# One program instead of three blocks: written order on every engine, attention buffers over local ones, q and k transposed together

## The chip, the cores and the metric

One Trainium2 chip, all 8 cores of it. Each core runs the same program on its own data, nothing is exchanged between cores, and the time is that of the slowest core, in device microseconds (us). A core has a TensorE (PE: matmuls, and PEld: its weight loads), a VectorE (DVE), a ScalarE (ACT), a GpSimd (POOL) and a SyncE (SP), which issues all transfers here. Each engine takes its own instructions in order and waits on semaphores for the others.

## The reference

```
x = L0_attn_x                                        # (4, 1024, 256)
x = x + 0.5 * local_ffn(layernorm(x))                # block 1
x = x + attention(layernorm(x))                      # block 2
x = x + 0.5 * local_ffn(layernorm(x))                # block 3, same weights as block 1

def local_ffn(x):                                    # two layers
    for l in range(2):
        q, k, v = split(shift_token(x) @ wqkv[l], 3) # 8 heads of 64
        q, k = rotary_xpos(l2norm(q) * q_scale[l], l2norm(k) * k_scale[l])
        x = x + local_attention(q, k, v) @ wo[l]     # windows of 128: own block and the one before
        h = layernorm(shift_token(x)) * ln_g[l] + ln_b[l]
        a, g = split(h @ w1[l] + b1[l], 2)
        x = x + (a * gelu(g)) @ w2[l] + b2[l]

def attention(x):                                    # 16 heads of 16, causal, over the whole sequence
    q, k = rope(rmsnorm(x @ Wq)), rope(rmsnorm(x @ Wk))
    return softmax(q k^T / 4, causal) (x @ Wv) @ Wo
```

A core holds one sequence (1024 tokens, 8 tiles of 128) and writes one part of it (5 tiles), so block 3 works on tiles 2 to 7 in its first layer and 3 to 7 in its second.

## The kernel before, in words

Three functions are called one after the other: `local_block` (phase ffn1), `attention_block` (attn) and `local_block` again (ffn2). Each allocates its own SBUF and PSUM, hands x over through DRAM (`x_cur`, `x_res`), and ends with `between_iterations` (L100 on): a barrier of all engines, semaphores cleared, a second barrier. The next block's transfers, among them its first weights, are issued after that.

In a local block the unit of work is one tile of one layer, called n: 16 in ffn1, 11 in ffn2 (27 in all, 26 of them with queries). Its stages: H transposes x (and x shifted by one token, which a transfer makes); A1 multiplies by wqkv; on the way to A2, ACT squares, DVE sums and multiplies by the rotary tables, POOL adds (L1143), takes the power -1/2 (AN, L1151) and multiplies q and k by it (L1156); A2 transposes q and k on PE (L644); S computes rough scores on PE (L665) whose row maxima DVE takes (L1029) for the softmax; M transposes the maxima; C computes the scores transposed with the maximum subtracted (L687 to L690) and ACT takes the exponential; PV weighs v; D1 and D2 project by wo; E1, EN, E2 are the second layernorm; FA, FB are w1 with gelu and F2 is w2, for groups of two tiles. All f32 products are made of three fp32r matmuls of high and low parts (L636, L637, L638); ACT writes the high part, DVE or POOL the low one.

For the f32 accuracy of q and k each head is stored twice: POOL writes `qk_twice` with every head's 64 columns double, so that one transpose of 128x128 gives one head twice over, once for the high part and once for the low part on the other 64 partitions:

```
eng.tensor_tensor(qk_twice[:, g], by_cos[:, g, :] ... .to_broadcast([P, H, 2, HD]), inv ..., ALU.mult)
transposes(("qk"[g], n, half), [qk_twice[:, g, h, :, :] for h in range(half * HP, (half + 1) * HP)])
```

The order of the stages on every engine comes from one plan per block: `SCHEDULES` gives each stage a time and each tile a turn, `whole_plan` sorts by the sum, and all engines follow the same sorted list. PSUM has 8 banks: in a local block 4 for `work` (taken in turn), 1 for the rough scores S, 2 for C, 1 for PV. In the attention block: 2 for work, 3 for rough scores, 2 for scores, 1 for the sums.

The attention block works on pairs of tiles, p = 0 to 3; pairs 1 to 3 have queries. Stages: L1, L2 layernorm; N transposes; A1 multiplies by Wq, Wk, Wv; P splits q and k into parts; A2 transposes them (L1509); then rough scores of all heads (L1537) with maxima on DVE (L1853); M; C scores (L1520) with exponentials on ACT (L1697) and PV (L1553); R, D, Y bring the result out; E1, E2 the layernorm for block 3. Rough scores of pair p+1 are written among the C of pair p.

Of the kernel before, what the change touches and what calls it, by code (L numbers as in the profile page):

```python
# [24 lines left out]

class Events:
# [9 lines left out]
    def value(self, name):  # L45

        return self.count[name]

    def wait(self, engine, name):
        if self.has(name):  # L50
            engine.wait_ge(self.semaphore, self.value(name))

class Banks:

    def __init__(self, banks, ready, free, uses):
        self.banks, self.free = banks, free
        self.number = {use: n for n, use in enumerate(uses)}
        self.filled = Events(ready, uses)  # L60

    def of(self, use):
        return self.banks[self.number[use] % len(self.banks)]

    def freed(self, use):

        return self.free[self.number[use] % len(self.banks)]

    def fill(self, engine, use):

        turns = self.number[use] // len(self.banks)
        if turns:
            engine.wait_ge(self.freed(use), turns)
        return self.of(use)

    def has(self, use):
        return use in self.number

    def fills(self, use):

        return self.filled.value(use)

    def turn(self, use):

        return self.number[use] // len(self.banks) + 1

    def wait_filled(self, engine, use):
        self.filled.wait(engine, use)
# [16 lines left out]
def between_iterations(nc, semaphores):  # L105

    runs = []
    for number in sorted(s.num for s in semaphores):
        if runs and runs[-1].stop == number:
            runs[-1] = range(runs[-1].start, number + 1)  # L110
        else:
            runs.append(range(number, number + 1))
    nc.all_engine_barrier()
    for run in runs:
        nc.gpsimd.sem_clear(run)
    nc.all_engine_barrier()

class Constants:

    def __init__(self, nc, ctx, c, edge_mask, edge_keep):
        self.c, self.edge_mask, self.edge_keep = c, edge_mask, edge_keep
        self.step, self.done, self.edge_in = (ctx.enter_context(nc.semaphore(f"consts_{n}")) for n in ("step", "done", "edge_in"))

        self.room = None

    def load(self, sp):
        sp.dma_start(self.c["band_edge"][:, :], self.edge_mask[0]).then_inc(self.edge_in, 16)
        sp.dma_start(self.room, self.edge_mask[1]).then_inc(self.edge_in, 16)  # L130
        sp.dma_start(self.c["edge_keep"][:, :], self.edge_keep).then_inc(self.edge_in, 16)

    def build(self, pool):
        chain = Chain(pool, self.step)
        chain.step(pool.memset(self.c["ident"][:, :], 0.0))
        chain.step(pool.memset(self.c["band"][:, :], 0.0))
        chain.step(pool.memset(self.c["minus_half"][:, :], -0.5))
        chain.wait()

        chain.step(pool.affine_select(out=self.c["ident"][:, :], in_=self.c["ident"][:, :], compare_op=ALU.not_equal,  # L140
                                      fill=1.0, base=0, pattern=[[-1, P]], channel_multiplier=1))
        chain.step(pool.affine_select(out=self.c["band"][:, :], in_=self.c["band"][:, :], compare_op=ALU.is_ge,
                                      fill=MASKED, base=P, pattern=[[-1, 2 * P]], channel_multiplier=1))
        chain.wait()
        chain.step(pool.affine_select(out=self.c["band"][:, :], in_=self.c["band"][:, :], compare_op=ALU.is_ge,
                                      fill=MASKED, base=0, pattern=[[1, 2 * P]], channel_multiplier=-1))

        chain.wait()
        pool.tensor_copy(self.c["ident_bf"][:, :], self.c["ident"][:, :])
        pool.tensor_copy(self.c["ident_r"][:, :], self.c["ident"][0:16, 0:16])  # L150
        pool.tensor_copy(self.c["band_bf"][:, :], self.c["band"][:, :])
        pool.wait_ge(self.edge_in, 16 * 3)
        pool.tensor_copy(self.c["band_edge_T"][:, :], self.room).then_inc(self.done, 1)
        pool.wait_ge(self.done, 1)

    def wait(self, engine):
        engine.wait_ge(self.done, 1)
# [21 lines left out]
def local_block(nc, phase, c, x_cur, w, rope, layers, schedule, x_0=None, x_res=None, result=None,  # L179
                prelude=None, stored=None):  # L180

    _, T, D = x_cur.shape
    L, _, QKV = w["wqkv"].shape
    INNER = QKV // 3
    HD = w["q_scale"].shape[1]
    H = INNER // HD
    HID = w["w2"].shape[1]
    NT = T // P
    KD, KI = D // P, INNER // P

    HF = HID // P
    HT = HID - HF * P
    KH = HF + 1
    FT = 2
    FN = FT * P

    RQ = 3
    HP = H // 2
# [27 lines left out]
    def layer_of(n):  # L236
        return order[n][0]

    def tile_of(n):
        return order[n][1]  # L240
# [1814 lines left out]
```

## Time and profile before

| | us |
|---|---|
| median of three runs | 1205.3 |
| the three runs | 1195.65, 1205.3, 1236.61 |
| span of the profiled execution, slowest core (core 5) | 1233.8 |
| spans of its 8 cores | 1207.4 to 1233.8 |
| busy in that span: PE, DVE, ACT, POOL | 944.6, 675.7, 507.5, 458.4 |
| idle of PE in that span (1233.8 - 944.6) | 289.2 |

The profile shows one execution. Its span of 1233.8 us lies next to the highest of the three runs (1236.61), 2.6% above the median, so sums made on it are brought to the median by the ratio. PE is the busiest engine; its idle time is where the other engines or a transfer set the pace. "PEclk" is the clock granted to TensorE as a share of full speed.

### The profile page before, as it was taken

Reading aid. Unit: us, or ns where it says so; the run is one execution under the profiler, and the core shown is the slowest. Engines: PE = TensorE matmul, PEld = TensorE weight load, DVE = VectorE, ACT = ScalarE, POOL = GpSimd, SP = SyncE. Lnnn points to the kernel's source line nnn. Section 1 sums busy time; section 2 is a strip of 40 time slices with the busy share of each in tenths; the row PEclk is TensorE's granted clock in tenths of the full one; section 3 lists DMA queues with packets and bytes.
Section 4 is the critical chain, followed back from the end, with each engine's and each line's share of the span. In section 5 each row is a group of like instructions: output and inputs, shape, how many; then the busy total and the mean of one; then the engine's idle time right before and its main releaser. Section 6 shows DMA issues by size and latency. Waiting matters only on the chain. (4 is left out here: it accounts for less than half of the span.)

```text
span 1233.8 us, 17215 instructions; the slowest of 8 cores (1207.4 to 1233.8 us)
## 1 busy us (share of the span) xinstructions
PE 944.6 (77%) x6022; PEld 795.1 (64%) x6022; DVE 675.7 (55%) x1888; ACT 507.5 (41%) x912; POOL 458.4 (37%) x529
## 2 busy tenths in 40 slices
PE   2479998899989999652588899981367878677896
PEld 1358887888888898552455555551356768566786
DVE  4756755545667463314688777023366734458542
ACT  2334453534454443211235666751134553335541
POOL 1757553545546520133320200000556412655221
PEclk9667887777888887765678999995677998888998
DMA  6300001000110000014000000007001110001000
GB/s 145 102 13 10 10 8 53 7 12 7 35 41 12 7 10 12 13 57 111 0 1 1 1 2 10 1 27 169 2 23 35 52 50 15 6 27 35 5 19 28
DMA packets 56596, 36.08 MB, mean 29 GB/s; under 512 B 31043, under 2 KB 51904, under 8 KB 56512
## 3 DMA queue, kind: packets, MB, share of 16 engines
q1 hardware_dynamic: 56512, 34.99, 10.6%
q8 instruction: 49, 0.80, 0.3%
q14 instruction: 35, 0.29, 0.1%
HBM read 28.62 MB, written 3.28 MB: 26 GB/s over the span
## 5 line engine op out<-in xcount | busy, mean ns | idle before, releaser
L1180 POOL TENSOR_TENSOR ffn_actT_lo<-ffn_act,ffn_actT_hi 128x256 fp32r<-128x256 f32 (+1 forms) x84 | 57.7, 691 | 167.4 <-ACT ffn_actT_hi L922 166.6
L1143 POOL TENSOR_TENSOR ffn_room<-ffn_room 128x512 f32<-128x512 f32 x53 | 67.6, 1276 | 137.6 <-DVE ffn_room L1012 137.6
L636 PE MATMUL ffn_work_ps<-ffn_hnT_hi,ffn_w_hi 128*128 128x256 f32 (+1 forms) x336 | 104.1, 311 | 10.2 <-issue 9.3
L644 PE MATMUL ffn_work_ps<-ident,ffn_qk_twice 128*128 128x128 f32 x424 | 76.3, 348 | 39.0 <-POOL ffn_qk_twice L1156 38.6
L1156 POOL TENSOR_TENSOR ffn_qk_twice<-ffn_room,ffn_inv 128x1024 f32<-128x1024 f32 x53 | 102.3, 1950 | 2.1
L637 PE MATMUL ffn_work_ps<-ffn_hnT_lo,ffn_w_hi 128*128 128x256 f32 (+1 forms) x336 | 102.6, 306 | 0.0
L638 PE MATMUL ffn_work_ps<-ffn_hnT_hi,ffn_w_lo 128*128 128x256 f32 (+1 forms) x336 | 102.3, 305 | 0.0
L1853 DVE CUSTOM_DVE_ANT_0 attn_s_ps<-attn_s_ps,attn_rough_mask 128x512 f32<-128x512 f32 (+3 forms) x160 | 91.3, 628 | 16.5 <-PE attn_s_ps L1537 16.2
L875 ACT ACTIVATE ffn_probs<-ffn_st_ps 128x512 f32<-128x512 f32 (+1 forms) x108 | 59.4, 558 | 87.9 <-PE ffn_st_ps L690 87.2
L644 PEld LDWEIGHTS ffn_work_ps<-ident,ffn_qk_twice 128*128 128x128 f32 x424 | 65.4, 181 | 46.2 <-POOL ffn_qk_twice L1156 44.8
L1083 DVE SCALAR_TENSOR_TENSOR ffn_act<-ffn_work_ps,ffn_b,ffn_act 128x256 f32<-128x256 f32 (+1 forms) x84 | 38.6, 463 | 94.5 <-PE ffn_work_ps L638 79.2
L636 PE MATMUL ffn_work_ps<-ffn_wqkv_hi,ffn_hT_hi 128*128 128x512 f32 x160 | 75.0, 469 | 19.8 <-DVE ffn_hT_lo L939 16.4
L704 PE MATMUL ffn_o_ps<-ffn_v,ffn_probs 128*128 128x65 f32 x416 | 86.2, 300 | 0.0
L689 PE MATMUL ffn_st_ps<-ffn_qA,ffn_kA 128*128 128x256 f32 (+1 forms) x216 | 82.6, 383 | 0.0
L1520 PE MATMUL attn_st_ps<-attn_qT,attn_kT 128*128 128x256 f32 x288 | 76.3, 347 | 6.2 <-ACT attn_probs L1697 5.4
L665 PE MATMUL ffn_s_ps<-ffn_kA,ffn_qA 128*128 128x256 f32 (+1 forms) x208 | 51.5, 333 | 37.5 <-DVE ffn_top L1029 36.5
L1151 POOL TENSOR_TENSOR ffn_inv<-ffn_inv,minus_half 128x16 f32<-128x16 f32 (+1 forms) x27 | 78.4, 2903 | 2.2
L636 PEld LDWEIGHTS ffn_work_ps<-ffn_hnT_hi,ffn_w_hi 128*128 128x128 f32 x336 | 69.3, 206 | 13.1 <-issue 11.4
L702 PE MATMUL ffn_o_ps<-ffn_v,ffn_probs 128*128 128x65 f32 x368 | 77.6, 297 | 0.0
L1029 DVE CUSTOM_DVE_ANT_0 ffn_s_ps<-ffn_s_ps,band 128x256 f32<-128x256 f32 (+1 forms) x176 | 69.0, 433 | 13.3 <-PE ffn_s_ps L665 13.0
L1520 PEld LDWEIGHTS attn_st_ps<-attn_qT,attn_kT 128*128 128x128 f32 x288 | 52.2, 200 | 30.8 <-ACT attn_probs L1697 18.6
L637 PE MATMUL ffn_work_ps<-ffn_wqkv_lo,ffn_hT_hi 128*128 128x512 f32 x160 | 71.2, 445 | 0.0
(205 smaller groups left out, 2752.4 us busy)
## 6 DMA issues: line engine op xcount, KB each, us to landing
ffn_staged<-in_L_ffn_wqkv SPq DMA_DIRECT2D x16, 384.0 KB, 5.3
ffn_staged<-in_L_ffn_w SPq DMA_DIRECT2D x16, 341.0 KB, 3.2
ffn_rot<-in_rope_local SPq DMA_DIRECT2D x27, 128.0 KB, 3.8
ffn_x_shift<-ffn_x_tok SPq DMA_DIRECT2D x47, 63.5 KB
ffn_staged<-in_L_ffn_wo SPq DMA_DIRECT2D x8, 256.0 KB, 4.5
ffn_staged<-in_L_ffn_w SPq DMA_DIRECT2D x4, 384.0 KB, 3.8
ffn_x_tok<-in_L_attn_x SPq DMA_DIRECT2D x8, 128.0 KB, 3.8
ffn_staged<-in_L_ffn_w SPq DMA_DIRECT2D x4, 256.0 KB, 4.0
```

Source lines behind the costliest of these rows:

```text
L636: eng.matmul(out, ahi, bhi, start=(k == 0), stop=False)
L637: eng.matmul(out, ahi, blo, start=False, stop=False)
L638: last = eng.matmul(out, alo, bhi, start=False, stop=(k == len(parts) - 1))
L644: last = eng.transpose(bank[0:src.shape[1], m * P:(m + 1) * P], src, c["ident"][:, :])
L689: eng.matmul(out3, kA[:, h, a, :], queries(qA, h), start=False, stop=False)
L702: eng.matmul(out[:, m, :], probs[:, (j - 1) % 2, h, P:2 * P], v1[:, of_v(j - 1), h, :], start=True, stop=False)
L704: last = eng.matmul(out[:, m, :], probs[:, j % 2, h, 0:P], v1[:, of_v(j), h, :], start=starts(j), stop=True)
L1029: last = eng.tensor_tensor_reduce(rough, rough, band[:, keys], 1.0, MASKED, ALU.add, ALU.max, top[:, n % 2, h:h + 1])
L1151: chain.step(eng.tensor_tensor(inv[:, n % 2, mine], inv[:, n % 2, mine], c["minus_half"][:, mine], ALU.pow))
L1156: eng.tensor_tensor(qk_twice[:, g], by_cos[:, g, :].rearrange("p (h a d) -> p h a d", a=1, d=HD) .to_broadcast([P, H, 2, HD]), inv[:, n % ...
L1520: last = eng.matmul(bank[:, m * PT:(m + 1) * PT], kT[:, h // 2, j * P:(j + 1) * P], qT[:, h // 2, h % 2, n % 2, :], start=True, stop=not m ...
L1853: last = eng.tensor_tensor_reduce(keys, keys, mask, 1.0, MASKED, ALU.add, ALU.max, to)
```

## The change

- **One program.** The three calls, the barriers and the semaphore clears between them are gone. x stays in SBUF for all three blocks (`x_tok`, and `res` for the residual); `x_cur` and `x_res` in DRAM are gone. Tiles are numbered through: n = 0 to 15 (block 1), 16 to 26 (block 3), and the weights of all blocks are one list of 56 pieces through the same three staging slots.
- **Order.** `SCHEDULES` is gone. `ORDER` is a table with a list of stages for each of SP, PE, ACT, DVE, POOL, written separately, so that the engines no longer follow one list. Stages are finer: A1 by q, k, v; A2 by half of the heads; C by pair of heads; F by chunk; Z by tile; U, CC, PP (attention) by head and by pair of keys. `WORK_BANKS` names the bank of every use of `work`.
- **PSUM.** 5 banks for `work`, 2 for scores, 1 for sums, all through. The rough scores S and U now go to the 5 work banks, not to 1 (local) or 3 (attention) of their own.
- **SBUF.** The attention's large buffers lie on the local ones: `kT`, `qT` on qA, qB, kA, kB, hnT, actT; its weights on wqkv; mask, a_o_tok on w1; `a_probs`, `a_v1` on probs, v1. So their first writers wait for the last readers of block 1, and back again for block 3. The mask of the rough scores (stage AR) is loaded after the last F of block 1.
- **q and k together.** POOL writes q and k of a head side by side, and one transpose gives both: 8 per tile, not 16. ACT then makes three copies of 64 partitions (q, k, and q's high part a second time), where it made two of 128.
- **Moved between engines.** The layernorm EN and the affine part of E2 go from DVE to ACT, with one more copy on ACT; POOL computes the shift for it. The v of attention is written by ACT directly (POOL copied it). The two halves of the rotary sine product are one instruction.

```diff
-        local_block(nc, "ffn1", c, x_cur, ffn, a["rope_local"], ...)
-        attention_block(nc, "attn", c, a["L0_attn_x"], x_cur, x_res, ...)
-        local_block(nc, "ffn2", c, x_cur, ffn, a["rope_local"], ...)
+    todo = {engine: order_of(engine) for engine in ("SP", "PE", "ACT", "DVE", "POOL")}
...
-        work_ps = [pb(f"work_ps{n}", [P, 512]) for n in range(4)]
-        s_ps = pb("s_ps", [P, 2, 2 * P])
+        work_ps = [pb(f"work_ps{n}", [P, 512]) for n in range(N_WORK)]
...
-                            for g in normed(n):
-                                eng.wait_ge(qk_done.semaphore, qk_done.value((n, g)))
-                                for half in range(2):
-                                    transposes(("qk"[g], n, half), [
-                                        qk_twice[:, g, h, :, :].rearrange("p a d -> p (a d)")
-                                        for h in range(half * HP, (half + 1) * HP)])
+                        transposes(("qk", n, half), [qk[:, n % 2, h, :, :].rearrange("p a d -> p (a d)")
+                                                     for h in range(half * HP, (half + 1) * HP)])
...
-                            for g in normed(n):
-                                for half in range(2):
-                                    high(("qk"[g], n, half))
+                        for g in normed(n):
+                            eng.activation((qA, kA)[g][0:HD, heads, n % RQ, :], view[g * HD:(g + 1) * HD], ACT.Copy)\
+                               .then_inc(hi_sem, 1)
+                        if full(n):
+                            eng.wait_ge(hi_sem, hi_done.value(("q", n, half)))
+                            eng.activation(qA[HD:P, heads, n % RQ, :], qA[0:HD, heads, n % RQ, :].bitcast(F32), ACT.Copy)\
+                               .then_inc(hi_sem, 1)
...
+                    if stage == "AR":
+                        sp.wait_ge(work_ready, work.fills(*((x, last_group[1], m) for x in "ga" for m in range(KH))))
+                        load(rough_mask_in, rough_mask[:, :, :], a["rough_mask"].rearrange("m p k -> p m k"))
```

The list of PE in `ORDER` where block 3 begins (CC and PP are the attention of pair 3, H and A1 of tiles 16 and 17 are block 3):

```
"... PP.3.0.2.0 CC.3.0.3.2~3 PP.3.0.2.1 H.16 CC.3.1.0.0 H.17 "
"A1.16.1 CC.3.1.0.1~2 PP.3.0.3.0~1 A1.17.0 CC.3.1.0.3 ...
```

**First place: PE from block 1 to the attention.** Before, PE's instructions around the end of ffn1 (`actT` is the last w2 product, the branches are the ends of blocks):

```order
L636 MATMUL ffn_work_ps<-ffn_w_hi,ffn_actT_hi 128x256
L637 MATMUL ffn_work_ps<-ffn_w_lo,ffn_actT_hi 128x256
L638 MATMUL ffn_work_ps<-ffn_w_hi,ffn_actT_lo 128x256
L499 UNCONDITIONAL_BRANCH
L1496 UNCONDITIONAL_BRANCH
L1509 MATMUL attn_work_ps<-ident,attn_h_tok 128x128 x4
L1501 MATMUL attn_work_ps<-attn_wqk_hi,attn_hT_hi 128x256
```

Now, around the end of the last w1 product of block 1 (`hnT` is w1; `wqk` is the attention's projection of pair 2, `kT,qT` its first rough scores, `qk_parts` its transposes, `actT` the last w2 product of block 1):

```order
L841 MATMUL work_ps<-hnT_hi,w_hi 42x256
L842 MATMUL work_ps<-hnT_lo,w_hi 42x256
L843 MATMUL work_ps<-hnT_hi,w_lo 42x256
L841 MATMUL work_ps<-wqk_hi,hT_hi 128x512
L842 MATMUL work_ps<-wqk_lo,hT_hi 128x512
L843 MATMUL work_ps<-wqk_hi,hT_lo 128x512
L841 MATMUL work_ps<-wqk_hi,hT_hi 128x512
L842 MATMUL work_ps<-wqk_lo,hT_hi 128x512
L843 MATMUL work_ps<-wqk_hi,hT_lo 128x512
L1005 MATMUL work_ps<-kT,qT 128x384 x16
L849 MATMUL work_ps<-ident,qk_parts 128x128 x16
L841 MATMUL work_ps<-w_hi,actT_hi 128x256
```

The projections of pairs 0 to 2 and the first rough scores stand ahead of block 1's last w2 product; before, everything of the attention stood behind it and the barrier.

**Second place: PE from the attention to block 3.** Before (`wo` is the attention's last product):

```order
L1503 MATMUL attn_work_ps<-attn_wo_hi,attn_oT_lo 128x256
L1456 UNCONDITIONAL_BRANCH
L631 UNCONDITIONAL_BRANCH
L644 MATMUL ffn_work_ps<-ident,ffn_x_tok 128x128
L644 MATMUL ffn_work_ps<-ident,ffn_x_shift 128x128
L636 MATMUL ffn_work_ps<-ffn_wqkv_hi,ffn_hT_hi 128x512
```

Now, a quarter of the way through the scores of pair 3 (`st_ps`, `o_ps`: scores and sums of the attention; `x_tok`, `wqkv`: H and A1 of block 3):

```order
L1048 MATMUL o_ps<-a_probs,a_v 17x256 x4
L849 MATMUL work_ps<-ident,x_tok 128x128
L849 MATMUL work_ps<-ident,x_shift 128x128
L1025 MATMUL st_ps<-qT,kT 128x256 x2
L849 MATMUL work_ps<-ident,x_tok 128x128
L849 MATMUL work_ps<-ident,x_shift 128x128
L841 MATMUL work_ps<-wqkv_hi,hT_hi 128x512
L842 MATMUL work_ps<-wqkv_lo,hT_hi 128x512
```

H of tiles 16 and 17 and parts of their A1 stand inside the attention's last pair.

**Third place: ACT in the steady part of block 1.** Before, the copies of one tile's q and k (`qA`, `kA`) and what follows:

```order
L883 ACTIVATE ffn_qB<-ffn_work_ps 8x8x128
L822 ACTIVATE ffn_qA<-ffn_work_ps 128x4x128 x2
L822 ACTIVATE ffn_kA<-ffn_work_ps 128x4x128 x2
L822 ACTIVATE ffn_oT_hi<-ffn_work_ps 128x512
L849 ACTIVATE ffn_v<-ffn_work_ps 128x8x64
L858 ACTIVATE ffn_qk_twice<-ffn_work_ps 128x512 x2
```

Now, at such a place (`hn` is the layernorm that DVE made before):

```order
L1195 ACTIVATE hn<-x_shift,shift_by,rstd 128x128
L1235 ACTIVATE actT_hi<-act 128x256
L1149 ACTIVATE qA<-work_ps 64x4x128
L1149 ACTIVATE kA<-work_ps 64x4x128
L1153 ACTIVATE qA<-qA 64x4x128
L1224 ACTIVATE act<-work_ps,b 128x256
L1149 ACTIVATE qA<-work_ps 64x4x128
L1149 ACTIVATE kA<-work_ps 64x4x128
L1153 ACTIVATE qA<-qA 64x4x128
L1235 ACTIVATE actT_hi<-act 128x256
L1224 ACTIVATE act<-work_ps,b 128x256
L1176 ACT_TABLE_LOAD
```

Each half of the heads has three copies, and gelu (`act`) and exponential (`probs`) stand in closer turns; the table loads are 36 in the whole program, where they were 26.

## Rows read from the trace of the kernel before

**Rows 1.** Stretches of core 5: length, busy us (and instructions) per engine, clock, DMA.
```profile
0.00:100.00 100.00, 48.13 (x196) 38.25 (x196) 57.99 (x134) 30.47 (x49) 52.93 (x68) 0.76 0.33 81
100.00:500.00 400.00, 370.10 (x2360) 339.66 (x2360) 232.70 (x645) 177.81 (x321) 188.13 (x210) 0.79 0.06 17
500.00:535.00 35.00, 23.00 (x149) 21.21 (x147) 10.62 (x29) 8.67 (x21) 7.54 (x13) 0.72 0.03 10
535.00:622.00 87.00, 36.24 (x150) 30.56 (x151) 41.36 (x130) 16.81 (x31) 33.08 (x39) 0.60 0.22 59
622.00:766.00 144.00, 126.53 (x841) 81.12 (x840) 118.46 (x397) 81.43 (x139) 15.03 (x17) 0.93 0.00 1
766.00:826.00 60.00, 55.81 (x485) 32.68 (x483) 7.52 (x19) 40.50 (x73) 0.95 (x2) 0.97 0.03 10
826.00:872.00 46.00, 8.11 (x34) 5.66 (x32) 16.89 (x32) 5.69 (x9) 8.98 (x15) 0.63 0.51 125
872.00:960.00 88.00, 58.95 (x284) 48.50 (x285) 49.23 (x115) 31.47 (x55) 49.90 (x47) 0.75 0.07 21
960.00:1200.00 240.00, 195.52 (x1389) 177.19 (x1388) 131.18 (x365) 107.90 (x201) 95.46 (x113) 0.91 0.09 27
```
**Rows 2.** PE at the first join: timeline (start, duration, idle before), group of 533 to 548.
```profile
544.33 0.30 PE L638 MATMUL ffn_work_ps<-ffn_w_hi,ffn_actT_lo 43*128 43x256 f32 x1
561.89 1.11 PE L1509 MATMUL attn_work_ps<-ident,attn_h_tok 128*128 128x128 f32 x4 [17.26 <-DVE attn_h_tok L1772]
L636 PE MATMUL ffn_work_ps<-ffn_w_hi,ffn_actT_hi 128*128 128x256 f32 (+1 forms) x12 | 5.3, 441 | 2.0 <-POOL ffn_actT_lo L1180 2.0
```
**Rows 3.** Groups of instructions of core 5: count, busy us, mean ns, idle before.
```profile
L644 PE MATMUL ffn_work_ps<-ident,ffn_qk_twice 128*128 128x128 f32 x424 | 76.3, 348 | 39.0 <-POOL ffn_qk_twice L1156 38.6 <-ACT ffn_qB L883 0.4
L1156 POOL TENSOR_TENSOR ffn_qk_twice<-ffn_room,ffn_inv 128x1024 f32<-128x1024 f32 x53 | 102.3, 1950 | 2.1
L1143 POOL TENSOR_TENSOR ffn_room<-ffn_room 128x512 f32<-128x512 f32 x53 | 67.6, 1276 | 137.6 <-DVE ffn_room L1012 137.6
L822 ACT ACTIVATE ffn_qA<-ffn_work_ps 128x512 fp32r<-128x512 f32 x52 | 29.1, 593 | 54.0 <-PE ffn_work_ps L644 54.0
L1650 ACT ACTIVATE attn_qT<-attn_work_ps 64x512 fp32r<-64x512 f32 x24 | 14.2, 592 | 19.4 <-PE attn_work_ps L1509 19.2
L901 ACT ACTIVATE ffn_hnT_hi<-ffn_work_ps,ffn_lnb,ffn_lng 128x128 fp32r<-128x128 f32 x52 | 21.0, 454 | 69.7 <-PE ffn_work_ps L644 69.7
L922 ACT ACTIVATE ffn_actT_hi<-ffn_act 128x256 fp32r<-128x256 f32 (+1 forms) x84 | 33.1, 395 | 14.6 <-DVE ffn_act L1083 14.6
L913 ACT ACT_TABLE_LOAD x13 | 16.7, 1283 | 0.2
```
**Rows 4.** Stretches of core 7.
```profile
100.00:500.00 400.00, 345.19 (x2518) 312.94 (x2517) 239.10 (x670) 186.19 (x343) 197.03 (x222) 0.96 0.07 18
840.00:1180.00 340.00, 281.10 (x1678) 253.89 (x1678) 180.35 (x478) 136.91 (x250) 143.28 (x156) 0.73 0.09 24
```
**Rows 5.** PE in 100 to 500 us: a wait (total us, times, longest) and a group.
```profile
PE ffn_s_ps L665 <- DVE ffn_top L1029: 6.2, 8, 1.1
...
L644 PE MATMUL ffn_work_ps<-ident,ffn_qk_twice 128*128 128x128 f32 x208 | 33.4, 328 | 0.8 <-ACT ffn_qB L883 0.4 <-POOL ffn_qk_twice L1156 0.3
```
**Rows 6.** Transfer of the rough mask: size and time from issue to landing.
```profile
attn_rough_mask<-in_rough_mask SPq DMA_DIRECT2D x1, 1024.0 KB, 8.1
```
**Rows 7.** Groups of PE in 872 to 960 us of core 5.
```profile
L644 PE MATMUL ffn_work_ps<-ident,ffn_qk_twice 128*128 128x128 f32 x72 | 15.7, 394 | 18.1 <-POOL ffn_qk_twice L1156 18.1
L665 PE MATMUL ffn_s_ps<-ffn_kA,ffn_qA 128*128 128x256 f32 x25 | 6.9, 361 | 9.9 <-DVE ffn_top L1029 9.9
```
**Rows 8.** Waits of PE in 950 to 1200 us: total us, times, longest.
```profile
PE ffn_s_ps L665 <- DVE ffn_top L1029: 8.5, 5, 3.9
...
PE ffn_work_ps L644 <- POOL ffn_qk_twice L1156: 7.8, 9, 2.7
```

**Rows 9.** Another stretch of core 5.
```profile
860.00:1200.00 340.00, 254.48 (x1670) 225.69 (x1671) 182.35 (x483) 139.57 (x256) 152.47 (x170) 0.85 0.09 27
```

More of the change, by code:

```diff
@@ L102, in wait @@
         self.engine.wait_ge(self.semaphore, self.count)
[L105 to L157, printed above, removed]
@@ L160, in inverse_root, with fresh @@
+def fresh(seen, what):
+    if what in seen:
+        return False
+    seen.add(what)
+    return True
 def inverse_root(eng, chain, x, result, half, square):
@@ new lines, in build_program @@
+    x_0 = a["L0_attn_x"]
+    w = {n: a[f"L0_ffn_{n}"] for n in ("wqkv", "q_scale", "k_scale", "wo", "ln_g", "ln_b", "w1", "b1", "w2", "b2")}
+    wa = {n: a[f"L0_attn_{n}"] for n in ("Wq", "Wk", "Wv", "Wo", "q_norm_w", "k_norm_w")}
+    L, _, QKV = w["wqkv"].shape
+    INNER = QKV // 3
+    HD = w["q_scale"].shape[1]
+    H = INNER // HD
+    HID = w["w2"].shape[1]
+    NT = T // P
+    KD, KI = D // P, INNER // P
+    HF = HID // P
+    HT = HID - HF * P
+    KH = HF + 1
+    FT = 2
+    FN = FT * P
@@ new lines, in build_program @@
+    RQ, VR, RR = 3, 4, 2
+    HP = H // 2
+    HALF = HD // 2
+    assert D == 2 * P and H * HD == INNER and HD == 64 and H == 8 and 0 < HT < 64 and L == 2 and NT == 8
+    AD = wa["q_norm_w"].shape[0]
+    AH = D // AD
+    AHALF = AD // 2
+    NP, PT = NT // 2, 2 * P
+    PARTS, NEG = 4, 2
+    HR = PARTS * AD
+    KQ = AH * HR // P
+    HG = 4
+    NG = AH // HG
+    VW = AD + 1
+    SW = 512 // P
+    QUERY_PAIRS = range(EDGE // 2, NP)
+    assert 2 * HR == P and AD == AH and NT == 2 * SW
+    passes = [(0, 0), (0, 0), (EDGE - 1, EDGE), (EDGE, EDGE)]
@@ new lines, in build_program, with pass_of, layer_of, tile_of @@
+    NPASS = len(passes)
+    order = [(p, t) for p, (keys_from, _) in enumerate(passes) for t in range(keys_from, NT)]
+    number = {at: n for n, at in enumerate(order)}
+    N = len(order)
+    def pass_of(n):
+        return order[n][0]
+    def layer_of(n):
+        return order[n][0] % L
+    def tile_of(n):
+        return order[n][1]
+    def full(n):
+        return tile_of(n) >= passes[pass_of(n)][1]
+    def starts(n):
+        return n == 0 or pass_of(n - 1) != pass_of(n)
+    def ends(n):
+        return n == N - 1 or pass_of(n + 1) != pass_of(n)
@@ new lines, in is_edge, with last_of @@
+    def is_edge(n):
+        return tile_of(n) == EDGE
+    def last_of(p):
+        return number[p, NT - 1]
+    BEFORE, AFTER = last_of(1), number[2, passes[2][0]]
+    fulls = [n for n in range(N) if full(n)]
+    group_at, groups = {}, []
+    for n, (p, t) in enumerate(order):
+        if full(n):
+            if (p, t // FT) not in group_at:
+                group_at[p, t // FT] = len(groups)
+                groups.append([])
+            groups[group_at[p, t // FT]].append(n)
+    place = {n: (f, i) for f, group in enumerate(groups) for i, n in enumerate(group)}
@@ new lines, in build_program, with normed, before @@
+    last_group = [max(f for f, group in enumerate(groups) if pass_of(group[0]) == p) for p in range(NPASS)]
+    FIRST_AFTER = last_group[1] + 1
+    def normed(n):
+        return (0, 1) if full(n) else (1,)
+    def before(n):
+        earlier = [m for m in fulls if m < n]
+        return earlier[-1] if earlier else None
+    SLOTS, SLOT = 3, QKV // 2
+    of_layer = ([("qkv", half, k) for half in (1, 0) for k in range(KD)] + [("o", i, 0) for i in range(KI // 2)]
+                + [("1", x, k) for x in range(2) for k in range(KD)]
+                + [("2", m, min(m + 3, HF)) for m in range(0, HF, 3)] + [("2", HF, KH)])
```

2842 lines of the change are left out of this document (1343 added, 1499 removed), and 179 rows, old and new, of tables (ORDER, SCHEDULES).

## The prediction

> **What bounds the kernel now.** I read the stretches of core 5 first: they say where PE works and where it sits. The whole span has 289 us of idle PE, and it is not spread evenly [rows 1]. In the steady part of block 1 (100 to 500 us) PE is busy for 370.1 of 400 us: PE sets the pace there, with 30 us idle. Around the two joins it does little: 36.2 of 87 us between the last gelu of block 1 (about 535) and the first rough score of the attention (622), and 8.1 of 46 us between the last scores of the attention (826) and the first transposes of q and k in block 3 (872). The granted clock there is 0.60 and 0.63, nearer to the lower level (1.2 GHz) than to 2.4 GHz, so even the work that is done there goes slowly. The start (48.1 of 100 us) and the filling of block 3 (59.0 of 88) are the other thin stretches. Between 622 and 766 us DVE is busy for 118.5 of 144 us with the maxima of the rough scores, and PE for 126.5: DVE sets that pace, with PE close behind. From 766 to 826 PE is busy for 55.8 of 60.
>
> Then the timeline at the first join: PE's last product of block 1 starts at 544.33, the attention's first transposes at 561.89, after 17.26 us of waiting for the layernorm of the first pair, which had waited for barrier and reload [rows 2].
>
> **The change, part by part**, on the profiled execution. Its span is 1233.8 us, and the run beside it 1236.6; I sum against 1236.6 and bring the result to the median at the end.
>
> 1. *Transposes of q and k.* 424 instructions keep PE busy for 76.3 us, 0.180 us each [rows 3]. 208 go, 37.4 us. What that is worth in the steady part follows from two cores at different clocks. Core 7 ran it at a clock of 0.96, core 5 at 0.79: 345.19/2518 = 0.137 us of PE per matmul against 370.10/2360 = 0.157, 13% less, but only 6.7% more matmuls in the same 400 us [rows 1, 4]. So a saved us of PE gives about half a us, unless the chain beside PE gets shorter too. It does: POOL's product of q and k takes 1.95 us for 1024 elements, twice per tile, and the nearest row for 512 elements is the sum at 1.28 us [rows 3]: 1.3 us less per tile on the way to A2. And the scores S, for which PE waits 6.2 us here because they have one bank [rows 5], get five. In the 400 us stand 208 transposes, 13 tiles at 16 each, so a tile turns in 31 us; they keep PE for 33.4 us [rows 5], of which half goes, 17 us, plus 6 us of waits. Worth between 8 us (half of the 17, no more) and 38 us (all of it and most of the 30 us of idle PE). I take 23, all of the removed work and wait, since PE is 93% busy there.
>
> 2. *Start.* The same shorter chain, and the weights that are needed first are asked for among the x tiles. Three of the 16 tiles pass their A2 there, and 52 us of PE are idle. From 0 to 15 us; I take 6 (3 x 1.3 us of chain and 3 x 8 x 0.180/2 us of PE).
>
> 3. *First join.* Nothing of the attention that precedes the first rough score needs block 1 to be over; only pair 3 does. Of the 87 us between 535 and 622, the work itself does not go away. PE's 36.2 us [rows 1] contain about 15 us of block 1's last w2 (36 products, 12 in each of three forms, one of which is in [rows 2]) and 21 us of attention at a clock of 0.60, which now stands ahead of the last gelu or beside it; part of pair 2, which came later before, comes too: some 5 us by my estimate. That is 26 us, of which 12 fall into idle PE of the stretch 500 to 535 (35 - 23). The last gelu is late by 14 us. Then a new wait: the mask lies on w1, its load of 1 MB may start only after the last w1 product, and the first rough maximum on DVE waits for it. It took 8.1 us to land [rows 6]; five banks are full by then, so PE's 16 rough scores, and the w2 products behind them, stand still, and all of DVE. So 87 - 14 - 8 = 65 us, less 3 us for block 1's last w2: its 15 us, 10 at the clock of 0.93, come into a stretch with 17.5 us of idle PE (144 - 126.5) and will not fit in whole. I take 62. Bounds: 30 us if that work hides nowhere and the 12 us of idle PE are lost as well (87 - 36 - 12 - 8, and 1 rounded off), 79 us if all hides but the mask.
>
> 4. *Attention itself.* Same 160 rough scores and 288 score products, same DVE work. From -5 to 5; I take 0.
>
> 5. *Second join.* q and k of tiles 16 and 17 are projected inside pair 3's scores, and their transposes and copies wait only for the last scores, since kT and qT lie on qA and kA. So the first A2 of block 3 stands where the attention's last score stands: 46 us earlier [rows 1]. The 8.1 us that PE did there go into the stretch 766 to 826, at the upper level of the clock and into its 4 us of gaps: 6 us. Tiles 6 and 7 need the attention's last output, its layernorm and a shift transfer, but they come four tiles later. 40 us; 25 if the order stalls twice on a transfer as long as the mask's 8.1 us [rows 6], 46 at most.
>
> 6. *Filling of block 3.* In 872 to 960 us PE waits 18.1 us for the double q and k and 9.9 us for the maxima, and its 72 transposes cost 15.7 us [rows 7]. Half of the transposes go (7.8 us). The new order puts A1 of the next tile ahead of A2, so I let half of the 18.1 us go: 16 us; 5 to 29.
>
> 7. *Rest of block 3.* 7.8 us of waits for q and k, 8.5 us for maxima [rows 8], and 6 tiles x 8 x 0.180 = 8.6 us of transposes. Half: 12 us; 0 to 25.
>
> 8. *What it adds.* ACT: 52 more copies (a copy of 64 partitions takes 592 ns, one of 128 takes 593, so narrowing gives nothing), 30.8 us; the layernorm, 52 x 454 ns = 23.6 us; 26 copies at 395 ns = 10.3 us; 10 more table loads at 1283 ns = 12.8 us [rows 3]. 77.5 us in all, 507.5 to 585, near 3 us per tile. The steady part has ACT at 177.8 us for 13 tiles [rows 1], 13.7 us of each turn of 31; at 16.7 us ACT still has room, and PE's work hides it. I cost it at 0 here, and take it up as a rival. POOL loses 53 x (1.95 - 1.28) = 36 us, and DVE the layernorm and its affine part; neither sets the pace outside the first join. Transfers through DRAM go; they are inside the joins.
>
> Sum: 23 + 6 + 62 + 0 + 40 + 16 + 12 = 159 us. 1236.6 - 159 = 1077.6, a ratio of 0.871, and of the median 1205.3 that is 1050 us. The bounds of the terms add to 63 and 237; not all lie at one end at once, and half of that width, 43 us each way, gives 1009 to 1093.
>
> *The clock takes a part back.* What ran near full clock (attention and block 3, about 500 us after the change) runs at 0.79: at most 6.7% longer (the difference of cores 7 and 5 above), 33 us, so 1083 us. For it: PE gets denser. Against: core 7 at 0.73 did 1678 matmuls in 340 us of block 3, core 5 at 0.85 did 1670 [rows 4, 9]; and the thin stretches at 0.60 go.
>
> *The joins give half.* The engines' lists are fixed, and where an item stands too early, all behind it wait. If the first join gives 30 and the second 22, the sum is 159 - 32 - 18 = 109 and the time 1099 us.
>
> *ACT is exposed.* If all 77.5 us of new ACT work lie on the tiles' chain, 1050 + 76 = 1126 us. For it: the third copy stands between A2 and S, and the layernorm between E1 and E2. Against: ACT waited 54.0 us for the transposes ahead of its q copies alone [rows 3].
>
> *Slower than before.* The place is the steady tile: PE takes its items in a written order that crosses five or six tiles, and if one wait in it (ACT's third copy ahead of S, say) is late by its own length and what is queued behind, every tile pays. It decides at (159 + 24)/26 = 7 us for each of the 26 tiles with queries, a turn of 36 us where 29 is expected: 1050 + 182 = 1232 us. In the old order PE waited 30 us for 13 tiles, 2.3 us each [rows 1], so this needs three times that on top.
>
> *It does not do what it says*: the order is so bound by overlaid buffers that blocks run one after the other anyway. Then only 1, 2, 6 and 7 remain, 57 us, less half of ACT's 77.5: 19 us, near 1187 us. The waits in the code name single last readers, so this is unlikely.
>
> **How the numbers follow.** Forecast 0.62, clock 0.12, half joins 0.12, ACT 0.07, slower 0.03, no overlap 0.04. The range 1003 to 1115 takes in the forecast's own range whole, the clock and the half joins, and leaves out ACT and the last two: 14 in 100, and a few at the edges. About 2% is what a measurement of this kernel tells from no change (1181 to 1229). Faster takes all but the slower case and most of the no-overlap case: 0.94, within 2% 0.03, slower 0.03.
>
> **What would show it.** Right: transposes of q and k x216 near 40 us of PE; first rough scores near 560 us on a core like core 5 and the last attention scores near 745; no PE gap over 10 us between; the mask's landing as what the first maximum waits for; q and k transposes of block 3 within 3 us of the last scores; ACT near 585 us busy. Wrong: PE idle for 4 us and more per tile in the steady part; PE waits for ACT's copies in S; rough scores starting after 590; a clock below 0.8 in dense stretches of block 3 together with fewer matmuls per us than before.

## The result, and the profile after

The changed kernel takes 959.6 us (median), 0.799 of the kernel before (95% interval 0.796 to 0.803). Ratios leave out runs in which one die (four cores) was granted a lower clock than the other, which leaves two of the four runs of `t16` below (964.8 and 964.4 us), and the profiled execution of before, with a mean clock of 0.81 to 0.84 on its cores, stood lower than the 0.86 to 0.88 that the kernel before has in its runs near 1200 us. Forecast were 1050 us and a range of 1003 to 1115: the direction was right, the time lies 43 us below the range. The gain is 240 us where 155 were expected.

Stretches of core 2, the slowest (957.2 us), cut at the first transposes of q and k (58), at the first rough score (453) and at the last score of the attention (681), with a steady stretch of 100 to 340 that ends with block 1's last transposes; columns as in [rows 1]:

```profile
0.00:58.00 58.00, 17.52 (x56) 13.02 (x57) 30.30 (x59) 13.62 (x22) 24.95 (x50) 0.88 0.48 120
58.00:100.00 42.00, 30.83 (x137) 24.68 (x135) 32.02 (x87) 24.96 (x42) 31.73 (x36) 0.72 0.13 33
100.00:340.00 240.00, 229.35 (x1703) 210.11 (x1702) 174.23 (x468) 172.17 (x310) 146.23 (x184) 0.99 0.11 30
340.00:453.00 113.00, 102.14 (x801) 97.12 (x800) 68.75 (x200) 72.42 (x146) 49.26 (x83) 0.97 0.09 21
453.00:681.00 228.00, 196.13 (x1354) 124.65 (x1352) 144.69 (x457) 126.03 (x222) 38.51 (x50) 0.90 0.06 19
681.00:740.00 59.00, 48.50 (x298) 39.32 (x297) 48.74 (x121) 35.94 (x63) 45.60 (x54) 0.91 0.11 32
740.00:957.00 217.00, 190.94 (x1478) 177.55 (x1476) 118.84 (x326) 131.41 (x255) 90.14 (x124) 0.97 0.09 26
```

The third line is the one to look at. PE issues 1703/240 = 7.1 matmuls per us there, and sits idle for 10.7 of 240 us, 4%. The stretch of 100 to 500 us in [rows 1] and [rows 4] also holds the thin end of block 1, so here is the same work on all three cores: from the q and k transposes of the fourth tile to those of the sixteenth, 12 turns (before on core 5, before on core 7, and now):

```profile
100.60:441.00 340.40, 313.91 (x1970) 285.88 (x1971) 209.16 (x574) 154.61 (x277) 178.43 (x193) 0.79 0.07 19
99.50:412.00 312.50, 275.68 (x1968) 247.59 (x1969) 205.69 (x572) 153.54 (x277) 179.60 (x193) 0.96 0.07 20
94.60:342.60 248.00, 235.80 (x1758) 216.24 (x1756) 181.17 (x486) 177.72 (x319) 151.62 (x191) 0.99 0.11 30
```

Counted from the start of one tile's transposes to the next, a tile turns in 20.6 us now, where it took 28.1 us on core 5 and 25.8 us on core 7. PE was idle for 8 and 12% of that work and is idle for 5% now.

In all, PE's idle time falls from 289 to 957.2 - 815.4 = 142 us, and its busy time from 945 to 815 us. Of those 129 us the transposes are 76.3 - 31.6 = 45. The rest is the same matmuls at a mean clock of 0.94 where core 5 had 0.81; part of that is the low clock of the profiled execution, not the change.

Where the forecast looked for its marks, on the same core (source lines and tiles: minimum, median and longest ns, first and last start):

```profile
L849 PE MATMUL work_ps<-ident,qk x216: 270/273/421, 58.1 to 872.7; 128*128 128x128 f32 x108
L1005 PE MATMUL work_ps<-kT,qT x160: 220/440/796, 452.7 to 616.3; 128*128 128x512 f32 x96, 128*128 128x384 f32 x32, 128*128 128x128 f32 x16, 128*128 128x256 f32 x16
L1025 PE MATMUL st_ps<-qT,kT x288: 274/363/582, 490.3 to 680.6; 128*128 128x256 f32 x144
```

The first rough score stands at 452.7 (560 was forecast, 622 before), the last score at 680.6 (745 forecast, 826 before). The first q and k of block 3 are transposed about a us after that, in the stretch that begins at 681, which holds 298 matmuls in its 59 us.

The wait on the mask that was priced at 8 us is not there. The mask's transfer (start; size and time to landing), DVE at the first rough maximum (start, duration), and PE's waits from 430 to 500:

```profile
451.47 0.38 SPq L724 DMA_DIRECT2D rough_mask<-in_rough_mask  x1
rough_mask<-in_rough_mask SPq DMA_DIRECT2D x1, 1024.0 KB, 5.1
```
```profile
461.43 0.19 DVE L317 SCALAR_TENSOR_TENSOR a_inv<-root_sq,a_inv 128x32 f32<-128x32 f32 x1
461.54 0.68 DVE L1374 TENSOR_TENSOR awo_lo<-staged,awo_hi 128x512 fp32r<-128x512 f32 x1
462.14 0.56 DVE L1591 CUSTOM_DVE_ANT_0 work_ps<-work_ps,rough_mask 128x384 f32<-128x384 f32 x1
```
```profile
PE work_ps L1005 <- DVE by_sin L1560: 4.6, 1, 4.6
PE work_ps L1005 <- DVE a_top L1591: 4.3, 3, 4.0
```

The mask is asked for at 451.5 and lands in 5.1 us, by 457. DVE comes to its first maximum only at 462.1, without a wait: until then it works at the inverse roots of pair 2 and at a weight piece. PE, five banks full, waits for that work.

### The profile page after: what moved, and what is told of

Its sections match the earlier page's. It is cut to its first block and busy times, and to the rows that moved or that the text cites. A ratio compares the mean times of both kernels' runs of the same rounds, so it can differ in the third digit from the quotient of the medians.

```text
span 957.2 us, 17919 instructions; the slowest of 8 cores (950.2 to 957.2 us)
## 1 busy us (share of the span) xinstructions
PE 815.4 (85%) x5814; PEld 686.5 (72%) x5814; DVE 617.6 (65%) x1713; ACT 576.5 (60%) x1057; POOL 426.4 (45%) x577
## 5 line engine op out<-in xcount | busy, mean ns | idle before, releaser
L1591 DVE CUSTOM_DVE_ANT_0 work_ps<-work_ps,rough_mask 128x512 f32<-128x512 f32 (+3 forms) x160 | 90.9, 632 | 30.1 <-PE work_ps L1005 30.0
L841 PE MATMUL work_ps<-hnT_hi,w_hi 128*128 128x256 f32 (+1 forms) x336 | 95.8, 286 | 1.2 <-DVE x_tok L1500 1.1
L843 PE MATMUL work_ps<-hnT_hi,w_lo 128*128 128x256 f32 (+1 forms) x336 | 94.0, 281 | 0.0
L842 PE MATMUL work_ps<-hnT_lo,w_hi 128*128 128x256 f32 (+1 forms) x336 | 93.5, 279 | 0.0
L841 PE MATMUL work_ps<-wqkv_hi,hT_hi 128*128 128x512 f32 x160 | 73.1, 457 | 21.8 <-DVE hT_lo L1378 18.4
L1700 POOL TENSOR_TENSOR by_cos<-by_cos,by_sin 128x512 f32<-128x512 f32 x53 | 69.1, 1303 | 38.3 <-DVE by_sin L1401 38.2
L1025 PE MATMUL st_ps<-qT,kT 128*128 128x256 f32 x288 | 74.1, 351 | 10.8 <-ACT a_probs L1321 8.7
L1709 POOL TENSOR_TENSOR inv<-inv,minus_half 128x16 f32<-128x16 f32 (+1 forms) x27 | 78.1, 2891 | 2.2
L937 PE MATMUL o_ps<-v,probs 128*128 128x65 f32 x416 | 77.9, 276 | 0.0
L920 PE MATMUL st_ps<-qA,kA 128*128 128x256 f32 (+1 forms) x216 | 76.6, 356 | 0.0
L935 PE MATMUL o_ps<-v,probs 128*128 128x65 f32 x368 | 70.1, 272 | 0.9 <-DVE o_tok L1439 0.9
L1176 ACT ACTIVATE probs<-st_ps 128x512 f32<-128x512 f32 (+1 forms) x108 | 57.2, 556 | 12.5 <-PE st_ps L921 10.7
```

Source lines behind the costliest of these rows:

```text
L841: eng.matmul(to, ahi, bhi, start=(k == 0), stop=False)
L842: eng.matmul(to, ahi, blo, start=False, stop=False)
L843: last = eng.matmul(to, alo, bhi, start=False, stop=(k == len(parts) - 1))
L920: eng.matmul(to, kA[:, h, n % RQ, :], ring_of(qA, h, own, n), start=False, stop=False)
L935: eng.matmul(to[:, m, :], probs[:, (n - 1) % 2, h, P:2 * P], v1[:, (n - 1) % VR, h, :], start=True, stop=False)
L937: last = eng.matmul(to[:, m, :], probs[:, n % 2, h, 0:P], v1[:, n % VR, h, :], start=starts(n), stop=True)
```

## The experiments

Each is compared with the kernel before, run beside it. The sets ran on different chips, and the kernel before takes some 1217 us beside experiment 1 and 1199 to 1203 us beside the others, so ratios carry over from set to set better than times do. The stages `F`, `A2`, `C` and so on are those of the order's table.

**1. The joins closed by order alone.**

```diff
 PE, end of block 1
-F.5.4~5 E2.12 D1.15 N.0 D2.15 E2.13 BV.0.0~1 B1.0.0 F.6.0 ... (attention among block 1)
+F.5.5 E2.12 D1.15 D2.15 E2.13 F.6.0~1 Z.5.0~1 ... F.7.5 Z.7.0~1 N.0 BV.0.0~1 B1.0.0
 PE, end of the attention
-CC.3.0.3.2~3 PP.3.0.2.1 H.16 CC.3.1.0.0 H.17 A1.16.1 CC.3.1.0.1~2
+R.3.3 DD.3 Y.3 H.16~17 A1.16.1 A1.17.0~1
```

The same is done on every engine; `join1` has only the first of the two edits, `join2` only the second.

> The changed kernel with both joins closed again by order alone: on every engine all items of block 1 stand first, then all of the attention, then all of block 3; nothing else differs (same code, buffers, banks). Theory A, the joins brought about what was forecast and the rest of the gain is in the tiles: with terms of 62, 40 and part of 16 on the old clock, about 100 us are lost, 960 + 100 = 1060 us, and the time between the first q/k transposes and the last score of block 1 hardly moves. Rival B, the joins brought nearly all: 1150 us or more. Rival C, the joins brought little (what is moved only displaces work): under 1000 us.

> The changed kernel with only the first join closed: items of block 1 stand ahead of all attention items on every engine, block 3 still overlaps the attention. Theory A: the first join is worth about 60 us, 1020 us; PE then idles for 40 us or more between its last w2 product of block 1 and the first rough score. If overlap there only moves DVE's and PE's work about, 20 us, 980 us.

> The changed kernel with only the second join closed: all block 3 items stand behind the attention's on every engine, weights included. Theory A: about 40 us for the join, and up to 10 for its filling, 1000 to 1010 us; the first q/k transposes of block 3 then start some 45 us after the last score, where they start 1 us after it in the changed kernel. Join 1 and join 2 should add up to the run with both closed within 10 us if they are independent.

> The changed kernel itself beside the others on one chip: 960 us, and the clock granted to each core. The forecast feared a lower clock for denser work; if the clock of these runs is 0.94 again where the kernel before has 0.81 to 0.84, the clock moved the other way and part of the unforecast gain is clock.

| | median us | ratio to before |
|---|---|---|
| both closed | 1041.8 | 0.856 (0.853 to 0.860) |
| first closed | 1007.6 | 0.827 (0.823 to 0.831) |
| second closed | 997.6 | 0.820 (0.814 to 0.827) |
| the changed kernel | 965.2 | 0.792 (0.785 to 0.799) |

The first join brings 42 us, the second 32, both 77, so they add up. Theory A's size of 100 us was too large; rival B falls. With both closed, block 3's first q and k follow the last score by 35 us (724.8 to 759.8), not by 45. Block 1 of the kernel with both joins closed (core 1), and its first join:

```profile
58.00:341.00 283.00, 260.50 (x1846) 235.43 (x1845) 207.12 (x559) 197.34 (x352) 178.93 (x220) 0.95 0.11 30
341.00:503.00 162.00, 118.81 (x825) 111.72 (x824) 66.27 (x194) 72.74 (x145) 47.16 (x83) 0.81 0.08 21
503.00:725.00 222.00, 189.91 (x1298) 118.10 (x1296) 133.48 (x443) 119.43 (x211) 21.93 (x30) 0.88 0.02 4
725.00:760.00 35.00, 13.14 (x69) 9.27 (x68) 14.49 (x27) 9.15 (x16) 6.57 (x10) 0.71 0.24 69
760.00:1042.00 282.00, 237.48 (x1730) 215.70 (x1728) 166.21 (x436) 165.75 (x314) 143.42 (x187) 0.94 0.09 27
```

Block 1's transposes take the same 283 us. 341 to 503 is 50 us longer than the 112 us from 341 to 453 of the changed kernel, but the attention itself is then 6 us shorter (222 for 228), with 1298 matmuls in it for 1354: work that moves into the attention costs some time there. With both joins closed 14.4% of the time of before is still gained, some 175 us (1217 to 1042). That part needs neither join.

**2. The old order under the new code.** On top of both closed joins, the local blocks get one list for all engines, from the table of the kernel before. The five banks are taken strictly in turn, as the kernel before took its four, where the changed kernel's table picks one for every use. `plan4` also gets the banks of before.

```diff
 PE, block 1
-F.3.3 S.11.2 PV.9.0 S.11.3 A1.13.0~1 M.11 F.3.4 D2.8 F.3.5 A2.12.0~1 C.10.0~1 PV.9.1 A1.12.2 D1.9
+F.3.0~5 PV.9.1 S.11.3 A1.12.2 A2.12.0~1 M.11 A1.13.0~1 D1.9 S.12.0 Z.3.0~1 C.10.0~2 PV.10.0 C.10.3
```

> On top of the run with both joins closed (1042 us), both local blocks get the order of the kernel before: one list of stages sorted by its table of times, followed by every engine, stages not cut finer (one difference: v's projection stands later in the list, because the ring of v has 4 places where it had 6). Code, moved work, joint transposes and the five work banks stay; the attention keeps its new order. Theory O, the unforecast gain is the order written for each engine: back to 1130 us or more, with tiles of block 1 turning in 27 to 29 us. Rival K, it is the code (joint transposes, shorter chain, work moved to ScalarE): under 1070 us.

> As the run before this, but the banks of the local blocks too: four for work in turn and one for the rough scores alone. This prices the five banks under the old order. The trace of before showed 6.2 us of PE waiting for that bank in 13 tiles, so 10 to 15 us over the run with five if that is what they save, near 0 if the wait only moves. What is left between this run and the kernel before is code, the attention's own order and the missing reloads: 50 to 60 us by the forecast's terms.

Measured: 1224.1 us, 1.018 (1.013 to 1.024), and with the old banks 1236.6 us, 1.030 (1.025 to 1.034). Theory O holds, beyond what it expected: with the old order the new code is 2% slower than the kernel before. Where those 2% come from was not found, and the 50 to 60 us that `plan4` was expected to be ahead of before are not there. In the kernel of 1224 us a tile of block 1 turns in 26.2 us, near core 7's 25.8 before. Five banks are worth 12 us there. The order of the local blocks is worth 1224 - 1042 = 182 us; by the ratios, 1.018 - 0.856, it is 195. This is the order with all that goes with it: one list or one per engine, finer stages, the choice of banks. The old code was not run in a new order, so nothing here shows what the order would bring without the new code.

The instructions are the same 5814 matmuls, so the two profiles show how the time is made up. The mean over the 8 cores goes from 1036 to 1213 us: PE's busy time grows from 833 to 881 us, its idle time from 203 to 332. The mean clock falls from 0.91 to 0.85. The steady stretch of the kernel with the old order (core 2), then what PE and ACT waited for in it:

```profile
100.00:425.00 325.00, 276.51 (x1912) 250.54 (x1912) 193.58 (x525) 182.48 (x336) 166.18 (x207) 0.92 0.08 23
```
```profile
PE st_ps L908 <- ACT probs L1165: 12.1, 8, 2.9
PE work_ps L830 <- DVE wqkv_lo L1363: 8.1, 1, 8.1
PE work_ps L830 <- DVE by_sin L1390: 6.5, 1, 6.5
PE work_ps L884 <- DVE kA L1402: 5.2, 10, 1.2
...
ACT probs L1165 <- PE st_ps L910: 38.7, 30, 4.0
ACT v L1121 <- PE work_ps L832: 18.9, 12, 3.0
ACT hn L1194 <- PE work_ps L838: 18.4, 7, 6.4
```

The largest wait, 12.1 of the 48.5 us of idle PE, is for ACT's exponentials, with two banks for scores, and ACT waits for those same scores. They take turns: the `C` of a tile stand close together in the list that both follow. In the changed kernel other work stands between them, and none of PE's waits in 100 to 340 is longer than 1.8 us:

```profile
PE work_ps L849 <- DMA x_shift<-x_tok: 1.8, 1, 1.8
PE work_ps L841 <- POOL actT_lo L1744: 1.3, 1, 1.3
...
PE st_ps L919 <- ACT probs L1176: 0.8, 2, 0.5
```

Idle time costs twice. PE's busy time per matmul is 276.5/1912 = 0.145 us here and 229.4/1703 = 0.135 there; the granted clock is 0.92 in the stretch with gaps and 0.99, nearly the upper level, in the other.

**3. What the parts cost under each order.** The first edit (`t16`) does each joint transpose twice, the second (`act3`) one of ACT's three copies.

```diff
+for again in range(2):
     for m, h in enumerate(range(half * HP, (half + 1) * HP)):
         x = qk[:, n % 2, h, :, :].rearrange("p a d -> p (a d)")
         last = eng.transpose(bank[0:P, m * P:(m + 1) * P], x, ident[:, :])
...
+extra.step(eng.activation(qA[HD:P, heads, n % RQ, :], qA[0:HD, heads, n % RQ, :].bitcast(F32), ACT.Copy))
+extra.wait()
 eng.activation(qA[HD:P, heads, n % RQ, :], qA[0:HD, heads, n % RQ, :].bitcast(F32), ACT.Copy)
```

> The changed kernel with every joint transpose done twice into the same place, so 432 instead of 216; nothing else is touched. It puts back the TensorE work that the joint transposes removed and nothing of the chain. At 0.146 us each that is 31.6 us: 990 us if TensorE sets the pace everywhere, 975 if a saved us of TensorE is worth half a us, as the forecast took it, 965 or less if other engines set it.

> The changed kernel with q's high copy on ScalarE done twice for each half of the heads, 52 more instructions of 64x512, about 31 us of ScalarE work placed between the transposes and the rough scores. The forecast held ScalarE's added work for hidden: 960 to 968 us. If the chain through ScalarE is exposed, as its rival had it, 990 us.

> The kernel with both joins closed and the old order in the local blocks (1224 us), with every joint transpose done twice, as was done to the changed kernel, where 31.6 us of added TensorE work cost about 5 us in undisturbed runs. Theory O, with the old order each tile runs along its chain of engines, so TensorE's time stands on it: 1240 to 1255 us. Rival, TensorE has as much slack here as anywhere (its idle share is larger than in the changed kernel): 1230 us or less.

> The same kernel of 1224 us with q's high copy on ScalarE done twice, 31 us of ScalarE work, which cost the changed kernel 14 us. Theory O: the old order exposes ScalarE's copies, 1250 us or more, and by that slope the 77.5 us that the change gives to ScalarE explain why new code in old order is slower than the kernel before. Rival, the slope is that of the changed kernel or less: 1238 us or less.

| added | under the new order | under the old order (1.018) |
|---|---|---|
| 216 transposes | 964.6 us, -1 to +5 | 1227.5 us, 1.023 (1.019 to 1.027) |
| 52 copies on ACT | 977.9 us, 0.815 (0.810 to 0.820), +13 to 19 | 1250.5 us, 1.042 (1.038 to 1.046) |

The transposes cost next to nothing in either order. The expectation of 965 us or less and the rival of 1230 us or less hold:

```profile
L892 PE MATMUL work_ps<-ident,qk 128*128 128x128 f32 x432 | 56.2, 282 | 4.2 <-POOL qk L1731 2.6 <-ACT qB L1172 0.8 <-DVE by_sin L1412 0.8
L874 PE MATMUL work_ps<-ident,qk 128*128 128x128 f32 x432 | 67.4, 323 | 47.9 <-POOL qk L1713 47.9
```

The first line is of the new order (core 4): the transposes keep PE busy for 24.6 us more, and the run is at most 5 us longer. The second is of the old order (core 7). There the transposes take 67.4 us, where they took 36.6, but the idle time ahead of them is the same as without the doubling (49.2 us, until POOL's product comes). So the added work does not fill that gap. Over the 8 cores, PE's busy time grows by 17 us only (881 to 898) and its idle time shrinks by 10, while the mean clock goes from 0.853 to 0.861: part of the added work is paid back by a higher clock.

ACT's copies measured 629 ns each, 32.7 us. They cost 26 to 29 us under the old order, nearly their length, and 13 to 19 us under the new, about half: more than the 960 to 968 us expected, less than the rival's 990.

Both edits lengthen the same chain, from POOL's product over the transposes and ACT's copies to the rough scores. Only the one on ACT counts. So the length of that chain is not what sets the time. That leaves what stands behind the copies in ACT's list; no run here isolates it.

**4. One engine's list.**

```diff
 ACT
-A2.12.0~1 D1.9 WS.22 A1.12.2 EN.8 C.10.0~1 E2.8 C.10.2~3 H.14 A2.13.0 M.12
+A2.12.0~1 C.10.0 WS.22 C.10.1 EN.8 A1.12.2 D1.9 A2.13.0 E2.8 C.10.2~3 A2.13.1 H.14
```

> The changed kernel, where ScalarE takes the stages that TensorE feeds in TensorE's order: 111 of its 431 such items change place, everything else stays. If a list written for each engine by itself is what shortens the tiles, this gives back a good part: 985 us or more. If the finer stages and the order of TensorE alone do it, 960 to 970 us.

Measured: 1024.5 us, 0.855 (0.852 to 0.858). 111 items moved on one engine, 98 of them by three places or fewer and none by more than eight, cost 62 to 66 us, a quarter of the whole gain, with the same instructions, banks and lists of the other engines. Its steady stretch (core 3):

```profile
100.00:370.00 270.00, 239.59 (x1664) 216.35 (x1665) 170.38 (x456) 179.28 (x314) 143.31 (x182) 0.93 0.10 27
```

That is 6.2 matmuls per us, with 30 us of idle PE: the rate of core 7 before (1968/312.5 = 6.3) is back.

**5. EN put back.** The old order, with the normalising of the second layernorm on DVE again, at its place in the list:

```diff
 DVE
-D1.10 S.13.0 PV.11.0 S.13.1 D2.10 S.13.2 H.15 E2.9
+D1.10 S.13.0 PV.11.0 S.13.1 D2.10 S.13.2 EN.9 H.15 E2.9
```

> The kernel with both joins closed and the old order in the local blocks (1.018 of before), with one moved piece put back: VectorE, not ScalarE, normalises for the second layernorm (EN, 52 instructions, 23.6 us of ScalarE work by the row of before). Theory: under the old order ScalarE's work lies on the path one for one, as the 31 us added there cost 29 us, so this gives 20 us back, about 1200 us, level with the kernel before. Rival, VectorE is as exposed as ScalarE and nothing is won: 1215 to 1225 us.

Measured: 1259.6 us, 1.048 (1.042 to 1.054), 3% slower than with EN on ACT. The theory and its rival both fall. PE's largest wait in 100 to 425 (core 1) is new:

```profile
PE work_ps L839 <- DVE hn L1452: 16.3, 9, 3.4
```

PE's transposes of `hn` wait for DVE, which has other items ahead of it in its list. So under the old order the move to ACT pays in itself, though ACT is the engine whose added work hurts. The wait suggests that what counts is how soon PE gets `hn`, not how full either engine is; under the new order the move was not tried.

## Why the prediction was wrong, point by point

**What bounds the kernel.** The step that failed is "In the steady part of block 1 PE is busy for 370.1 of 400 us: PE sets the pace there, with 30 us idle". That was read on core 5 at a clock of 0.79, where slow matmuls hide the gaps. For the same tiles core 7, at 0.96, had 37 of 312 us idle, and it finished them 28 us sooner; its 55 us of idle PE in the 400 us of [rows 4] hold the thin end of block 1 too. What set the pace were the waits between the engines that the written order makes. Experiment 2 shows it: the same instructions in the old order leave PE idle for 332 us instead of 203. Experiment 4 shows it for one engine's list. Experiment 3 shows that PE's own work did not set the pace: 24.6 to 30.8 us more of it cost at most 5.

**Step 1, transposes and steady part (23 us, at most 38).** Mis-sized in both parts. The 12 turns of block 1 take 247 us, where they took 337 on core 5 and 309 on core 7: 90 us less, or 62 against the core with nearly the same clock. The transposes' PE time is worth at most 5 us for all tiles. The order of the stages, which the step put at nothing, is worth 182 us for both local blocks. The upper bound of 38 us was PE's removed work and idle time on core 5; the clock that comes back with fewer gaps was outside it. The turn of 31 us was a misreading as well: 13 tiles have their transposes in the 400 us, but between 100.6 and 439.3, so a turn took 28.1.

**Step 2, start (6 us).** The first transposes come later, not earlier: 58 against some 42 us. PE waits 20.6 us for one shift transfer there. The next three tiles pass faster: the third is level (81.7 against 81.6) and the fourth ahead by 6 us (94.6 against 100.6). A small term, right only in its sum.

**Step 3, first join (62 us, 30 to 79).** 42 us: inside its bounds, 20 us below the value. The wait named (the mask) does not occur; DVE's inverse roots take its place. The attention's own stretch grows from 222 to 228 us in the bargain.

**Step 4, attention (0, at most 5 either way).** Missed: from the first rough score to the last score it takes 222 us with both joins closed, against 201 before (621 to 822). These 21 us are a loss inside the gain of 175. The order of the local blocks is not their cause, as the attention takes 220 us in the kernel of experiment 2 too (581.4 to 801.8); what in the attention's own code or order causes them was not tried.

**Step 5, second join (40 us, 25 to 46).** 32 us. The mark held: q and k of block 3 follow the last scores within about a us, and no weight load stalls.

**Steps 6 and 7, block 3 (16 + 12 us).** Mis-sized with step 1, for the same reason. With both joins closed block 3 runs 282 us from its first transposes to the end (760 to 1042), where before it ran 361 (873 to 1234): 79 us, not 28.

**Step 8, ACT costs nothing.** The added work itself was sized right: ACT is busy for 577 us, where 585 were expected. That it hides was right by half at best: 32.7 added us cost 13 to 19 under the new order, and 26 to 29 under the old one. Busy shares could not tell, as 13.7 us in a turn of 31 looked like room.

**The rivals.** The clock did not fall, it rose: in 7 of 9 executions of the changed kernel every core had 0.91 to 0.95, where no run of the kernel before had more than 0.885 on any core. The Trainium skill, "TensorE: Matmul & The Clock Gate", section "Seeing it yourself", lets a die of dense matmuls fall to 13/16. Runs of both kernels show about that level on some dies (0.80 and 1010 us in one run of the changed kernel, 0.77 to 0.79 and 1247 us in one of before), but density alone does not bring it, as all 8 cores held 0.94 with PE busy for 85% of the span. With the doubled transposes 2 of 4 runs showed it, too few to say whether more work makes it likelier. "Half joins" put the two joins at 52 us and the forecast at 102; 77 lies halfway, and the rest outweighed it. "Slower" was the case to think through: its mechanism, a late wait in a written order paid by every tile, is real, with 62 us for experiment 4, but the change had removed such waits, not added them.

The range was too narrow below because all terms were bounded on the rows of one core at a low clock, and no case stood for an order that fits better everywhere. What in the order does it is settled in part: ACT's list alone, changed in the kernel with open joins, costs 62 to 66 us. How the 182 us divide between the engines' lists, the finer stages, the banks picked by use and the wider look-ahead was not tried.

## What to carry to other kernels

When a kernel's engines hand work to each other in a written order, price the order itself: an engine that is 92% busy with some work at a clock of 0.79 was 88% busy with the same work at 0.96, and idle time of this kind is what an order can remove. Read the core with the highest clock for what bounds a stretch, over the same tiles and not over the same us. Price added work by adding it to one engine at a time: here TensorE's was nearly free, and ScalarE's cost nearly its whole length under one order and half under another. A stage may belong on the engine that hands its result on soonest, and not on the one that is least busy.

## What was unexpected of the hardware

The gaps cost TensorE twice. The same 5814 matmuls keep PE busy for 814 us in the changed kernel, 833 us with the joins closed and 881 us with the old order as well (means of the 8 cores). PE is idle there for 15, 20 and 27% of the span, at mean clocks of 0.94, 0.91 and 0.85. So 48 of the 177 us between the last two are matmuls that take longer, and 129 are waits. It goes the other way too: 216 more transposes raised the mean clock of the kernel with the old order from 0.853 to 0.861, and PE's busy time grew by 17 us only, though the transposes themselves took 31 us more.

